# Latent attention on eight cores: steps of three slots, and a rearranged front, prologue and tail

### Which function is being tuned?

```python
q = rmsnorm(x @ wq_a.T) @ wq_b.T              # x: 2 x 4096 x 4096; H = 32 heads of 64 + 64
ckv, k_pe = split(x @ wkv_a.T, [256, 64])     # latent keys/values, shared rotary part
k_nope, v = split(rmsnorm(ckv) @ wkv_b.T, [64, 128])   # per head
q_pe, k_pe = rope(q_pe), rope(k_pe)
scores = where(causal, [q_nope, q_pe] @ [k_nope, k_pe].T * scale, min)
x = layernorm(x + (softmax(scores) @ v) @ wo.T)
gate = one_hot_sum(softmax(top_k((x @ Wq.T) @ keys.T, 16)))   # 64 experts of rank 8
x = layernorm(x + 2.0 * ((x @ A.T) * gate) @ B.T)
```

### Which lines change?

- The attention loop takes three slots to a step, and slot n's shift lies on row group n mod 3 (before: n mod 4), so that a step's three shifts go to three row groups. Ahead of a step's transposes and casts ScalarE does three exponentials. The places of the 16 units are as before. `mrow` has one buffer.
- The 16 first K and V units move into the query projection, beside heads 16 to 31; `wkvb` is loaded there, and two K tiles get their rotary part there. Four more K units stand among the prologue's maxima.
- The front goes `kv`, `tq`, `own`, `tk` from the start, with the query weights loaded ahead of the second group of x; the wait for the constants moves from the start to the first transposes.
- In the tail the next tile's transposes stand inside the A product, the router product after its 16th matmul; ScalarE takes them in two pairs, and VectorE gates a tile before it adds the one before.

```diff
 def work_units():
     order = []
     for b in range(8):
-        order += [((-1, b), "k", b), ((-1, b), "v", b)]
-        if b == 3:
-            order.append(((-1, b), "m", 0))
-    order += [((-1, 8), "k", 8 + b) for b in range(4)]
+        order += [((-1, 16 + 2 * b), "k", b), ((-1, 17 + 2 * b), "v", b)]
+    order.append(((-1, 35), "m", 0))
+    order += [((-1, 36 + b), "k", 8 + b) for b in range(4)]
...
-FRONT = [("kv", 0), ("kv", 1), ("tk", 0), ("own", 0), ("tk", 1), ("tq", 0), ("own", 1)]
-for _g in range(2, 8):
-    FRONT += [("kv", _g), ("tq", _g - 1), ("own", _g), ("tk", _g)]
+FRONT = []
+for _g in range(8):
+    FRONT += [("kv", _g)] + [("tq", _g - 1)] * (_g > 0) + [("own", _g), ("tk", _g)]
 FRONT += [("tq", 7)]
...
 def pe_shift(pe, v, s, h, i):
...
-    r = n % 4 * 32
-    m = v["mrow"][h % 2][r:r + 2, t * 128:(t + 1) * 128]
+    r = n % 3 * 32
+    m = v["mrow"][r:r + 2, t * 128:(t + 1) * 128]
...
 def pe_program(pe, v, s):
-    for b in range(8):
-        for unit in WORK[-1, b]:
-            if unit[0] != "m":
-                pe_work(pe, v, s, unit)
-        for g in range(b + 1):
-            pe_maxima(pe, v, s, 0, LAST[b] - b + g)
-        for unit in WORK[-1, b]:
-            if unit[0] == "m":
-                pe_work(pe, v, s, unit)
-    for unit in WORK[-1, 8]:
-        pe_work(pe, v, s, unit)
+    for t in range(NT):
+        for g in range(t + 1):
+            pe_maxima(pe, v, s, 0, LAST[t] - t + g)
+        for unit in WORK.get((-1, 32 + t), []):
+            pe_work(pe, v, s, unit)
...
     for h in range(H + 1):
-        for i in range(0, NS if h < H else 10, 2):
-            for j in (i, i + 1):
+        for i in range(0, NS if h < H else 9, 3):
+            for j in (i, i + 1, i + 2):
                 if h < H:
                     pe_shift(pe, v, s, h, j)
-            for j in (i, i + 1):
+            for j in (i, i + 1, i + 2):
                 if h < H:
                     pe_scores(pe, v, s, h, j)
-            for j in (i, i + 1):
+            for j in (i, i + 1, i + 2):
                 if 0 <= h * NS + j - LAG < H * NS:
                     pe_weighted(pe, v, s, h * NS + j - LAG)
...
 def pe_down(pe, v, s, t):
...
-    mm.then_inc(s["z_mm"], 1)
-    pe.wait_ge(s["q_ev"], t + 1)
-    pe.matmul(p["psQ"][:, 128:192], v["qrT"], v["keys"], start=True, stop=True).then_inc(s["sc_mm"], 1)
+        if kc == 31:
+            mm.then_inc(s["z_mm"], 1)
+        if kc % 8 == 7 and t + 1 < 8:
+            pe_turn(pe, v, s, t + 1, kc // 8)
+        if kc == 15:
+            pe.wait_ge(s["q_ev"], t + 1)
+            pe.matmul(p["psQ"][:, 128:192], v["qrT"], v["keys"], start=True, stop=True).then_inc(s["sc_mm"], 1)
...
 def act_program(act, v, s):
     for h in range(H + 1):
-        for i in range(0, NS if h < H else 10, 2):
-            for j in (i, i + 1):
+        for i in range(0, NS if h < H else 9, 3):
+            for j in (i, i + 1, i + 2):
                 if h < H:
                     act_weights(act, v, s, h, j)
-            for j in (i, i + 1):
+            for j in (i, i + 1, i + 2):
                 for unit in WORK.get((h, j), []):
                     act_work(act, v, s, unit)
...
     for t in range(3):
         act_norm1(act, v, s, t)
-    act_turned(act, v, s, 0)
+        if t == 0:
+            for q in range(4):
+                act_turned(act, v, s, 0, q)
     for t in range(8):
-        if t + 1 < 8:
-            act_turned(act, v, s, t + 1)
...
+        if t + 1 < 8:
+            act_turned(act, v, s, t + 1, 0)
+            act_turned(act, v, s, t + 1, 1)
+        act_router(act, v, s, t)
+        if t + 3 < 8:
+            act_norm1(act, v, s, t + 3)
+        if t + 1 < 8:
+            act_turned(act, v, s, t + 1, 2)
+            act_turned(act, v, s, t + 1, 3)
+        if t >= 1:
+            act_gated(act, v, s, t - 1)
         if t >= 2:
             act_norm2(act, v, s, t - 2)
```

More of the change, by code:

```diff
@@ L220, in layout @@
     v["wqb"] = [m(f"wqb{i}", o * KB, 16 * KB) for i, o in enumerate((48, 64, 144, 160))]
-    v["pe_scr"] = m("pe_scr", 192 * KB, 2 * KB)
-    v["a_scr"] = m("a_scr", 194 * KB, 4 * KB, F32)
-    v["b_scr"] = m("b_scr", 198 * KB, 2 * KB)
+    v["pe_scr"] = m("pe_scr", 1 * KB, 2 * KB)
+    v["a_scr"] = m("a_scr", 180 * KB, 4 * KB, F32)
+    v["b_scr"] = m("b_scr", 6 * KB, 2 * KB)
     v["wkvb"] = [m(f"wkvb{c}", (112 + 12 * c) * KB, 12 * KB) for c in range(2)]
     v["K"] = [m(f"K{i}", o, 8 * KB) for i, o in enumerate(
-        [(136 + 8 * i) * KB for i in range(4)] + [184 * KB + 512, 192 * KB + 512])]
-    v["Vx"] = [m(f"Vx{i}", 168 * KB + 8448 * i, 8448) for i in range(2)]
+        [136 * KB, 184 * KB + 256] + [(128 + 8 * i) * KB for i in range(2, 6)])]
+    v["Vx"] = [m("Vx0", 192 * KB + 256, 8448), m("Vx1", 176 * KB, 8448)]
     v["P"] = [m(f"P{i}", (40 + i if i < 8 else 10 + i) * KB, KB) for i in range(RING)]
@@ L231, in layout @@
     v["mt"] = m("mt", 6 * KB, 2 * KB)
-    v["mrow"] = [m("mrow0", 200 * KB + 512, 2 * KB), m("mrow1", 16 * KB, 2 * KB)]
+    v["mrow"] = m("mrow", 200 * KB + 512, 2 * KB)
     v["wsh"] = m("wsh", 202 * KB + 512, 256)
@@ L402, in pool_program @@
     for q in range(4):
-        pool_x(pool, d, v, s, 1, q)
-    for q in range(4):
         pool.dma_start(v["wqa"][:, q * 8192:(q + 1) * 8192],
                        d["wqa_r"][:, q * 8192:(q + 1) * 8192]).then_inc(s[f"wqa{q}"], 16)
+    for q in range(4):
+        pool_x(pool, d, v, s, 1, q)
     for g in range(2, 8):
@@ L416, in pool_program @@
         pool.dma_start(v["wqb"][i], d["wqb_r"][i]).then_inc(s[f"wqb{i}"], 16)
+    for c in range(2):
+        pool.dma_start(v["wkvb"][c], d["wkvbT"][c * 128:(c + 1) * 128, :]).then_inc(s["wkvb"], 16)
     pool.wait_ge(s["coso"], 32)
@@ L426, in pool_program @@
     stage_end(pool, s, 1)
-    for c in range(2):
-        pool.dma_start(v["wkvb"][c], d["wkvbT"][c * 128:(c + 1) * 128, :]).then_inc(s["wkvb"], 16)
     for i in range(2, 6):
@@ L597, in pe_program @@
     p = v["p"]
-    pe.wait_ge(s["const"], 7 * 16)
     for ph, g in FRONT:
@@ L606, in pe_program @@
         elif ph == "tk":
+            pe.wait_ge(s["const"], 7 * 16)
             pe.wait_ge(s["kv_cn"], 4 * (g + 1))
             pe.wait_ge(s["kv_kp"], g + 1)
-            if X_EV[ph, g] >= 2:
+            if g >= 1:
                 pe.wait_ge(s["x_ev"], X_EV[ph, g] - 1)
@@ L653, in pe_program @@
             mm.then_inc(s["q_rot"], 1)
+        for unit in WORK.get((-1, n), []):
+            if n == 16:
+                pe.wait_ge(s["wkvb"], 32)
+            pe_work(pe, v, s, unit)
     stage_end(pe, s, 1)
-    pe.wait_ge(s["wkvb"], 32)
     pe.wait_ge(s["kinit_k"], 2)
-    for b in range(8):
-        for unit in WORK[-1, b]:
-            if unit[0] != "m":
-                pe_work(pe, v, s, unit)
-        for g in range(b + 1):
-            pe_maxima(pe, v, s, 0, LAST[b] - b + g)
-        for unit in WORK[-1, b]:
-            if unit[0] == "m":
-                pe_work(pe, v, s, unit)
-    for unit in WORK[-1, 8]:
-        pe_work(pe, v, s, unit)
+    for t in range(NT):
+        for g in range(t + 1):
+            pe_maxima(pe, v, s, 0, LAST[t] - t + g)
+        for unit in WORK.get((-1, 32 + t), []):
+            pe_work(pe, v, s, unit)
     pe.wait_ge(s["kinit_p"], 4)
@@ L705, in pe_program @@
     pe.wait_ge(s["e_ev"], 64)
-    pe_turn(pe, v, s, 0)
+    for q in range(4):
+        pe_turn(pe, v, s, 0, q)
     for t in range(8):
-        if t + 1 < 8:
-            pe_turn(pe, v, s, t + 1)
         pe_down(pe, v, s, t)
@@ L713, in pe_program, with pe_turn @@
     pe_up(pe, v, s, 7)
[L716 to L725, removed]
+def pe_turn(pe, v, s, t, q):
+    pe.wait_ge(s["n1"], t * 4 + q + 1)
+    if t * 4 + q >= 2:
+        pe.wait_ge(s["t_ev"], t * 4 + q - 1)
+    for b in range(8):
+        mm = pe.transpose(v["p"][f"psT{q % 2}"][:, b * 128:(b + 1) * 128],
+                          v["x1"][t][:, (q * 8 + b) * 128:(q * 8 + b + 1) * 128], v["idn16"])
+    mm.then_inc(s["t_mm"], 1)
 def pe_down(pe, v, s, t):
@@ L787, in act_program @@
         act.copy(v["Q"][nope, h * 1024:(h + 1) * 1024], acc[nope, :]).then_inc(s["q_cp"], 1)
+        for unit in WORK.get((-1, n), []):
+            act_work(act, v, s, unit)
     stage_end(act, s, 1)
     act.wait_ge(s["kinit_d"], 2)
-    for b in range(9):
-        for unit in WORK[-1, b]:
+    for t in range(NT):
+        for unit in WORK.get((-1, 32 + t), []):
             act_work(act, v, s, unit)
     for h in range(H + 1):
-        for i in range(0, NS if h < H else 10, 2):
-            for j in (i, i + 1):
+        for i in range(0, NS if h < H else 9, 3):
+            for j in (i, i + 1, i + 2):
                 if h < H:
                     act_weights(act, v, s, h, j)
-            for j in (i, i + 1):
+            for j in (i, i + 1, i + 2):
                 for unit in WORK.get((h, j), []):
@@ L813, in act_program @@
         act.copy(v["qrT"], p["psQ"][0:16, 0:128]).then_inc(s["q_ev"], 1)
+        if t + 1 < 8:
```

(24 more changed lines are left out.)

### Where does the old version spend its time?

How to read it: one execution, slowest core, us unless ns; L and a number is a source line. 1 busy time by engine, 2 the same in 40 slices (tenths; PEclk the granted TensorE clock), 3 DMA queues, 4 the chain that set the end, 5 groups by cost and what they waited for, 6 DMA issues and landing times.

```text
span 2620.1 us, 57354 instructions; the slowest of 8 cores (2610.0 to 2620.1 us)
## 1 busy us (share of the span) xinstructions
PE 2391.4 (91%) x20232; PEld 1409.2 (54%) x20232; DVE 1208.7 (46%) x2456; ACT 1328.5 (51%) x2177; POOL 147.7 (6%) x160
## 2 busy tenths in 40 slices
PE   3699999569999999999999999999999999997684
PEld 2356643126666666666666666666644444444341
DVE  0011135336666666666666666666502111123454
ACT  0012234228888878888887888877710000006532
POOL 1000025500000000000000000000001010000000
PEclk9799999759999999999999999999999999998887
DMA  9987870300000000000000000000056665470112
GB/s 156 160 144 130 133 117 1 65 2 2 2 2 2 2 2 2 2 2 2 2 2 2 2 2 2 2 2 2 2 113 139 147 133 110 103 143 24 73 65 96
DMA packets 31515, 137.30 MB, mean 52 GB/s; under 512 B 3472, under 2 KB 7952, under 8 KB 21264
## 3 DMA queue, kind: packets, MB, share of 16 engines
q0 software_dynamic: 17168, 99.76, 22.4%
q1 hardware_dynamic: 14080, 33.88, 3.7%
HBM read 216.59 MB, written 16.78 MB: 89 GB/s over the span
## 4 chain that ended last, share of the span: by engine, by line
PE 86%; ACT 4%; DMA 3%; DVE 3%; issue 2%; another core or an unknown queue 1%; POOLq 0%; POOL 0%; DVEq 0%; ACTq 0%; SPq 0%
PE psE L698 16%; PE s L572 12%; PE pv L590 10%; PE s L543 10%; PE s L559 7%; PE psK L464 5%; PE psO L477 5%; PE wk L509 5%; PE psC L640 4%; PE psY L764 3%; PE s L569 3%; PE wk L500 2%; PE s L542 2%; DMA x<-x_r 2%; DVE st L1162 1%
## 5 line engine op out<-in xcount | busy, mean ns | idle before, releaser
L1067 DVE TENSOR_REDUCE pm<-s 128x1 f32<-128x512 f32 x1152 | 761.4, 687 | 416.2 <-PE s L543 407.0
L895 ACT ACTIVATE P<-s,consts 128x512 bf16<-128x512 f32 x1152 | 729.8, 685 | 121.4 <-PE s L572 108.9
L590 PE MATMUL pv<-Vx,P 128*128 128x129 bf16 x4608 | 449.6, 220 | 0.0
L698 PE MATMUL psE<-wo,Q 128*128 128x512 bf16 x2048 | 444.0, 380 | 5.5 <-DMA wo<-wo_r 4.5
L543 PE MATMUL s<-K,Q 128*128 128x512 bf16 x1152 | 441.4, 384 | 4.3 <-DVE pm L1067 4.0
L572 PE MATMUL s<-Q,K 128*128 128x128 bf16 x4608 | 377.4, 220 | 0.0
L590 PEld LDWEIGHTS pv<-Vx,P 128*128 128x128 bf16 x4608 | 329.4, 97 | 77.4 <-issue 0.3
L572 PEld LDWEIGHTS s<-Q,K 128*128 128x128 bf16 x4608 | 280.4, 98 | 132.9 <-issue 102.8
L698 PEld LDWEIGHTS psE<-wo,Q 128*128 128x128 bf16 x2048 | 200.7, 98 | 248.5 <-issue 8.3
L559 PE MATMUL s<-mrow,wsh 2*128 2x512 bf16 x1152 | 235.1, 384 | 0.3 <-ACT P L895 0.2
L901 ACT ACTIVATE mv<-mv,consts 128x1 f32<-128x1 f32 x8 | 2.3, 283 | 440.8 <-DVE mv L1109 440.8
(11 more groups left out here) (120 smaller groups left out, 1859.0 us busy)
## 6 DMA issues: line engine op xcount, KB each, us to landing
x<-x_r POOLq DMA_DIRECT2D x32, 1024.0 KB, 22.8
wo<-wo_r POOLq DMA_DIRECT2D x32, 1024.0 KB, 8.6
xres<-x_own SPq DMA_DIRECT2D x16, 1024.0 KB, 9.8
out<-x SPq DMA_DIRECT2D x32, 512.0 KB, 3.0
wqa<-wqa_r POOLq DMA_DIRECT2D x4, 2048.0 KB, 100.9
wqb<-wqb_r POOLq DMA_DIRECT2D x4, 2048.0 KB, 23.7
A<-A_r POOLq DMA_DIRECT2D x32, 128.0 KB, 8.5
B<-B_r POOLq DMA_DIRECT2D x4, 1024.0 KB, 17.3
```

Source lines behind the costliest of these rows:

```text
L590: mm = pe.matmul(out, v["P"][n % RING][:, b * 128:(b + 1) * 128], v["Vx"][h % 2][:, kb * VSTRIDE:kb * VSTRIDE + 129], start=(kb == 0), sto ...
L698: mm = pe.matmul(p[f"psE{t}"][:], v["Q"][:, h * 1024 + t * 128:h * 1024 + t * 128 + 128], v["wo"][k % 3][:, j * 512:(j + 1) * 512], start= ...
L895: act.activation(v["P"][n % RING], v["p"][f"s2_{n % 3}"][:], AF.Exp, scale=v["scale"]).then_inc(s["ex"], 1)
L1067: dve.reduce_max(pm[:, t * 8 + g:t * 8 + g + 1], v["p"][f"s1_{n % 2}"][:], axis=AX).then_inc(s["mx"], 1)
```

### How fast was the old version?

| what | value |
|---|---|
| time, median of 3 | 2624.77 us (2621.99 to 2689.92) |
| profiled execution: time, span | 2621.6 us, 2620.1 us |
| busy in the span: PE, ACT, DVE | 91%, 51%, 46% |
| 489 to 518 us (end of q, wait for wkvb): PE busy | 0.59 of 29 us, clock 0.57 |
| 518 to 577 us (prologue): PE busy | 36.34 of 59 us, clock 0.53 |
| 577 to 1929 us (attention): PE, ACT, DVE busy | 1341.09, 1066.92, 874.54 of 1352 us, clock 1.00 |
| 2340 to 2621 us (tail): PE busy | 190.47 of 281 us, clock 0.85 |
| tail: PE psT waits for ACT xT | 21.1 us, 16 times |

### What did the forecast say?

The prediction took TensorE, which never rests in the attention, as the bound there. Its sum: 2625 + 33 (attention) - 46 (before the loop) - 35 (tail) - 5 (front) = 2572 us, range 2530 to 2610.

### Did it help?

New time over old: 1.0057, so slower.

The changed kernel took 2639.05 us (median of 4 runs), the kernel before 2624.91 (4 runs): ratio 1.0057, 95% interval 1.0034 to 1.008, so 0.6% slower. Some executions, one of the four of each kernel here, fell into the chip's slower state; the medians given are over all, and the undisturbed executions alone move no difference in this document by more than 0.7 us. The profiled execution spans 2637.1 us on its slowest core (core 4; before it was core 2, 2620.1 us).

The account below looks back on a forecast made before the run.

Parts of the forecast that it names:

- Three shifts abreast: Attention loop: twelve steps of three shifts, if three row groups run as abreast as two, save 2.5 us a head.
- Stalls behind K casts: Attention steps with a K unit and another: TensorE stalls 1.1, 1.1 and 0.9 us while ScalarE finishes exponentials and casts.
- Around the attention: Outside the loop: -46 us before its start, -35 in the tail, -5 from the front.
- the 36 maxima of the prologue: Before the loop: maxima that stay there, at VectorE's 0.76 us each, 27 us.
- its start of the loop near 540 us: Attention loop's first shift: near 540 us instead of 585.5, -46 us.
- some 3.5 us a head: Attention loop: all TensorE stalls behind ScalarE together, leaving net +1.0 us a head, +33 in all.
- 0.2 us of stall: Attention step with slots 9 and 11: TensorE's stall there, counted within some 3.5 us a head.
- The other way to a longer time: Loop and tail: stalls twice as long, delaying exponentials, +120 us; tail gives only 10; 2684 us; chance of slower 0.05.

### Why was the prediction wrong?

The forecast was 2572 us, faster by 2%, and the kernel took 2639, slower by 0.6% (1.0034 to 1.008).

**Main cause.** The attention in steps of three slots costs 102 us, more than the rest of the change gives. With the steps of two put back alone, and all else as changed, the kernel took 2537.1 us: 102 under the changed kernel, 89 under the one before. In a step of three, ScalarE does three exponentials before it empties the single staging bank `wk`, and less time lies between a row maximum's product and the work that needs VectorE to have reduced it; TensorE, which bounds the loop, then waits. A head went from 41.3 to 44.4 us in the mean of all 32, and one with all its units from 41.7 to 45.0: 2.6 us saved, 6.2 us of waits, 0.3 of which were there before.

**What held.**

- *Three shifts abreast* (a shift is the short product that puts the row maximum into a bank ahead of the scores). Forecast: 2.5 us a head, by six step openings of 0.42 us less. Free of waits, the steps of three add up to 38.8 us a head and those of two to 41.4, so 2.6 less. The Trainium skill ("TensorE: Matmul & The Clock Gate", "Part 3: Packing small matmuls — row/col tiling") says that matmuls in different row groups run concurrently and start about 4 ns apart. The trace agrees: three took 0.33 us to the first score, as two took 0.32, and in 7 of a head's 12 steps the median distance from one start to the next was 3 or 4 ns.
- *Stalls behind K casts.* Forecast: a step with a K unit and a later unit stalls 1.1, 1.1 and 0.9 us, as two casts end 3.85 us after the step's first shift while TensorE is there at 2.8. The three steps ran 1.24, 1.10 and 0.96 us over the time free of waits, 3.3 in all for 3.1; in one traced step at slots 15 to 17 the casts ended at 3.72 and TensorE was there at 2.77. With the K units moved to steps of their own, the same work took 2590.4 us, 48.7 less; with one of each later K unit's two casts left out, 2592.9. Not all of the 3.3 us is the K casts' own: in the two heads without K units these steps still ran 1.4 us over, for VectorE.
- *Around the attention.* Forecast: -51 us up to the loop's start (-5 for the front, -46 for the rest) and -35 in the tail; the profiled executions show -48.9 and -35.6. On the whole kernel, with the steps of two put back alone, they are -89 where the sum had -86. Inside this the 36 maxima of the prologue took 37 us and not the 27 that the forecast gave them, so its start of the loop near 540 us held by room that it did not account for.

**The step that failed.** The prediction gave TensorE "some 3.5 us a head" of stalls, and so a net of +1.0 us a head, +33 in all. A head with all its units has 6.2 us of waits and a net of +3.3; the whole loop grew by 101.5 us. The stalls behind the K casts were reckoned rightly. What the forecast put at nothing, without a reason, are waits for VectorE and the cost of wait instructions between the shifts: it had worked out ScalarE's side alone.

- *VectorE's row maxima,* about 1.6 us a head. The step with slots 9 and 11 had been given 0.2 us of stall; it ran 1.08 over. Slot 11's transposes need the maxima that slot 9 closes, now in the same step, and start 0.77 us after TensorE could have begun them, since VectorE's chain of four operations ends late. In the steps at slots 0 and 6, 0.62 and 0.21 over, no K or V unit stands ahead of the third maximum, and its product waits until VectorE has reduced the first one. No run gave the maxima a third bank or moved these units. This share is read from the traces, and from heads 30 and 31, which have no K units: there the step at slot 21 waits 0.43 us in the same way.
- *Waits between shifts,* about 0.8 us a head. At slots 10 to 14 each shift stands behind two waits, not one, and the shifts of the steps at slots 9 and 12 start over 0.34 and 0.45 us. With the repeats of the second wait left out the kernel took 2624.8 us, 14.3 less, or 0.45 us a head.

Together with the 3.3 us of the steps with a K unit and a later one this is 5.7 of the 6.2 us; the other 0.5 us, spread over the remaining steps, has no cause shown.

The loop grew by 101.5 us where +33 was forecast, 68 more, and the time missed the forecast by 67 (2639 - 2572). The other way to a longer time that the prediction named, stalls of twice the size, came near in size (6.2 for 3.5; its sum of +120 stands for 6.25, though twice 3.5 would give 7), but not by the reason given there. The K stalls came as reckoned, with nothing added by delayed exponentials; that it was near is luck.

### What carries over to other kernels?

When steps of a software pipeline are widened, count for each engine what it must do before it frees a shared single buffer. Here one more exponential per step turned a free staging bank into the limit, though ScalarE was busy in only 73% of the loop (before the change, 80%). Count too every pair of producer and consumer that was in different steps and now falls in one. Moving the K units to steps of their own gave back half the loss without changing any work. And judge a bundle by its parts: the changes around the loop were worth 3.3%, hidden by the loop's loss.

### What did the runs show of the hardware that was not expected?

- A wait that has long been met is not free on TensorE when the instructions behind it are meant to start together. The queue handled such waits 0.11 to 0.13 us apart. With one wait ahead of each of three shifts, in 7 of 12 steps the shifts started 3 to 4 ns apart (median), all three waits having been handled before the first of them. With two ahead of each they started 0.20 and 0.24 us apart (means of 31 heads), and the group took 0.76 us for 0.33. Leaving the repeats out gave 14.3 us in the whole kernel.
- With two banks for the row maxima, the product of every other maximum can start no sooner than about 1.3 us after the one before it in its bank (1.32 us in the step shown, with a reduction of 0.68 us between). Steps of two recorded no such wait in the loop: their maxima in one bank lay a whole step apart.
- The profile shows such losses only in part, since the modelled ends of the matmuls cover some of each. The sum of the recorded waits after the change (125 us in five kinds) is less than 6.2 us x 28 = 173 us in the heads with all their units alone; start-to-start times of steps were needed to see the whole.
